# Division steps all on VectorE, two kinds of products more on GpSimd, and new instruction orders in a decoder layer

## What was changed

All eight Newton steps become one VectorE instruction each, so the four `refine` of ScalarE and the four `newton` of GpSimd go. The mixes of batch 1 are done as those of batches 2 and 3: `part(1)` is new on GpSimd, and the three `mix(1, m)` move from VectorE to GpSimd. The products of the last two units (`hide(8)`, `hide(9)`) move from VectorE to GpSimd, for which ScalarE copies those units' second half out of the bank (`copy_up(8)`, `copy_up(9)`). Which tiles' products VectorE takes is dealt anew (`check` 1 to 2, `in` 5 to 3, `boost` 3 to 4, the others stay at 5), the order of the calls is new in all four compute streams, and TensorE's filler products (`fill`) go from 13 to 11.

```diff
         ON_VECTOR = {
-            "check": ((1, 1),),
-            "estimate": ((1, 0), (1, 1), (2, 0), (3, 0), (3, 1)),
-            "in": ((0, 1), (1, 0), (2, 0), (2, 1), (3, 0)),
-            "value": ((1, 1), (2, 0), (2, 1), (3, 0), (3, 1)),
-            "timed": ((1, 0), (1, 1), (2, 0), (2, 1), (3, 1)),
-            "boost": ((0, 1), (1, 1), (3, 1)),
+            "check": ((2, 1), (3, 1)),
+            "estimate": ((0, 0), (1, 1), (2, 0), (2, 1), (3, 0)),
+            "in": ((1, 0), (2, 0), (2, 1)),
+            "value": ((0, 0), (0, 1), (2, 0), (3, 0), (3, 1)),
+            "timed": ((1, 1), (2, 0), (2, 1), (3, 0), (3, 1)),
+            "boost": ((0, 1), (1, 1), (2, 1), (3, 1)),
         }
-        POOL_NEWTON = ((0,0),(1,0),(2,0),(3,0))
+        POOL_NEWTON = ()
-        POOL_UNITS = (0, 1, 2, 3, 4, 5, 6, 7)
+        POOL_UNITS = (0, 1, 2, 3, 4, 5, 6, 7, 8, 9)
-        POOL_MIXES = (2, 3)
+        POOL_MIXES = (1, 2, 3)
@@ GpSimd @@
+            part(1)
+            mix(1, 0)
             check(0, 0)
-            estimate(0, 0)
+            mix(1, 2)
             part(2)
-            newton(0, 0)
+            mix(1, 1)
+            check(0, 1)
+            part(3)
             mix(2, 0)
...
             hide(7)
+            hide(8)
+            hide(9)
             router_rstd(1)
@@ ScalarE @@
             exp_k(0, 0)
+            exp_r(0, 0)
+            log(0, 0)
             scale_shifted(1, 0)
-            exp_r(0, 0)
             scale_shifted(1, 2)
-            log(0, 0)
             inverse(0, 0)
+            exp_k(0, 1)
             scale_shifted(1, 1)
-            exp_k(0, 1)
-            refine(0, 0)
             exp_r(0, 1)
...
@@ VectorE @@
             quotient(0, 0)
-            mix(1, 0)
             weighted(0, 0)
-            mix(1, 2)
             value_scan(0, 0)
             numerator(0, 0)
-            mix(1, 1)
             weight_scan(0, 1)
             denominator(0, 1)
+            estimate(0, 0)
             quotient(0, 1)
             weighted(0, 1)
             value_scan(0, 1)
+            newton(0, 0)
             numerator(0, 1)
...
-            hide(8)
             logits(1)
             own_choice()
             scores(1)
-            hide(9)
...
```

More of the change, by code:

```diff
@@ L426, in router_rstd @@
                     .then_inc(r_rstd_done, 1)
+            part(1)
+            mix(1, 0)
             check(0, 0)
-            estimate(0, 0)
+            mix(1, 2)
             part(2)
-            newton(0, 0)
+            mix(1, 1)
+            check(0, 1)
+            part(3)
             mix(2, 0)
-            check(0, 1)
             estimate(0, 1)
-            part(3)
+            check(1, 0)
             mix(2, 2)
             mix(2, 1)
+            estimate(1, 0)
+            scale_and_shift(0)
+            check(1, 1)
             mix(3, 0)
[L439 to L442, removed]
             cross_in(0, 0)
-            cross_value(0, 0)
             cross_timed(0, 0)
@@ L447, in _ @@
             cross_residual(0, 0)
-            check(2, 0)
-            cross_value(0, 1)
+            mix(3, 2)
+            cross_in(0, 1)
             cross_timed(0, 1)
@@ L452, in _ @@
             cross_residual(0, 1)
+            check(2, 0)
             mix(3, 1)
-            newton(2, 0)
-            check(2, 1)
             own_scale_and_shift()
+            cross_in(1, 1)
             cross_value(1, 0)
-            estimate(2, 1)
+            check(3, 0)
+            cross_timed(1, 0)
+            cross_value(1, 1)
+            scale_and_shift(2)
             cross_boost(1, 0)
-            cross_in(1, 1)
+            hide(0)
             cross_residual(1, 0)
[L462 to L465, removed]
+            hide(1)
+            estimate(3, 1)
+            cross_boost(2, 0)
             cross_residual(1, 1)
-            hide(1)
-            check(3, 1)
-            cross_boost(2, 0)
+            hide(2)
             cross_residual(2, 0)
-            hide(2)
+            cross_value(2, 1)
             scale_and_shift(3)
-            cross_boost(2, 1)
+            hide(3)
             cross_residual(2, 1)
-            hide(3)
             hide(4)
-            cross_timed(3, 0)
+            cross_in(3, 0)
             cross_boost(3, 0)
@@ L726, in _ @@
             square_rows(1)
-            refine(2, 0)
-            square(0, 0)
+            log(2, 1)
             exp_k(3, 0)
             normalise(1)
-            log(2, 1)
             scale_own()
-            copy_x1(1, 0)
             exp_minus_x1(1, 0)
             exp_x1(1, 0)
-            inverse(2, 1)
+            copy_x1(1, 0)
+            copy_x1(1, 1)
             exp_r(3, 0)
             own_moments()
-            copy_x1(1, 1)
             exp_x1(1, 1)
+            exp_minus_x1(1, 1)
+            own_normalise()
             exp_k(3, 1)
[L742 to L745, removed]
+            inverse(2, 1)
             own_copy()
             seed(2)
-            copy_sums(0)
+            exp_r(3, 1)
             log(3, 0)
+            square(0, 0)
+            inverse(3, 0)
+            square(0, 1)
             log(3, 1)
-            A.preload_act_table_set(EXP_TANH)
-            inverse(3, 0)
             row_sums(2)
@@ L755, in _ @@
             square_rows(2)
+            A.preload_act_table_set(EXP_TANH)
             copy_up(0)
             tanh(0)
+            normalise(2)
+            tanh(1)
             inverse(3, 1)
             copy_up(1)
-            tanh(1)
-            normalise(2)
-            refine(3, 0)
+            exp_minus_x1(2, 0)
             exp_x1(2, 0)
+            copy_x1(2, 0)
             exp_x1(2, 1)
-            exp_minus_x1(2, 0)
-            copy_x1(2, 0)
             exp_minus_x1(2, 1)
@@ L770, in _ @@
             copy_up(2)
+            square(1, 0)
+            tanh(2)
+            copy_sums(0)
             copy_up(3)
-            tanh(2)
-            square(1, 0)
-            square(1, 1)
             tanh(3)
@@ L778, in _ @@
             square_rows(3)
+            square(1, 1)
+            copy_up(4)
             tanh(4)
+            normalise(3)
+            copy_up(5)
+            copy_sums(1)
+            tanh(5)
+            exp_x1(3, 0)
+            exp_minus_x1(3, 0)
             square(2, 0)
-            copy_sums(1)
-            copy_up(4)
-            normalise(3)
+            square(2, 1)
             keep_y(0)
[L785 to L788, removed]
+            exp_minus_x1(3, 1)
+            exp_x1(3, 1)
+            copy_up(6)
+            copy_x1(3, 0)
+            copy_sums(2)
+            tanh(6)
             keep_y(1)
[L790 to L793, removed]
+            copy_up(7)
             copy_x1(3, 1)
-            tanh(6)
-            exp_x1(3, 1)
-            copy_sums(2)
+            keep_y(2)
             tanh(7)
-            keep_y(2)
-            copy_up(7)
-            gate_exp(0)
             square(3, 0)
-            square(3, 1)
             tanh(8)
             keep_y(3)
+            copy_up(8)
+            gate_exp(0)
+            square(3, 1)
             tanh(9)
+            copy_up(9)
+            keep_y(4)
             copy_sums(3)
-            keep_y(4)
             keep_y(5)
+            keep_y(6)
             gate_exp(1)
-            keep_y(6)
             keep_y(7)
@@ L1025, in _ @@
             out_project(1, 1)
-            gate_means()
             project(2, 1, 1)
             project(3, 0, 0)
+            gate_means()
+            fill(0, 1)
             project(3, 2, 0)
-            fill(0, 7)
-            fill(0, 4)
             turn(1, 0)
@@ L1036, in _ @@
             project(3, 0, 1)
+            fill(0, 5)
+            fill(0, 7)
             project(3, 2, 1)
+            own_back()
             project(3, 1, 1)
-            own_back()
-            fill(0, 6)
-            route(0)
             out_project(2, 0)
             out_project(2, 1)
-            turn_sums(0)
+            fill(0, 0)
+            route(0)
             unit(0)
@@ L1047, in _ @@
             unit(2)
-            fill(1, 3)
             turn(2, 0)
+            unit_down(0)
             turn(2, 1)
+            unit_down(1)
             unit(3)
-            unit_down(0)
-            unit_down(1)
             out_project(3, 0)
             out_project(3, 1)
-            route(1)
[L1057 to L1062, removed]
+            turn_sums(0)
+            unit_down(2)
+            unit(4)
+            fill(1, 0)
+            fill(1, 1)
+            unit(5)
+            route(1)
             turn(3, 0)
             turn(3, 1)
-            unit_down(3)
+            turn_sums(1)
             unit(6)
             route(2)
-            unit_down(4)
+            unit_down(3)
             turn_sums(2)
             unit(7)
-            fill(3, 1)
+            unit_down(4)
             unit(8)
+            unit_down(5)
             unit(9)
-            unit_down(5)
+            unit_down(6)
             route(3)
-            unit_down(6)
+            unit_down(7)
             turn_sums(3)
```

(96 more changed lines are left out.)

24 lines of the change are left out of this document (11 added, 13 removed).

## The computation

```python
# first attention
xx = q_shift_1d(x)                         # a quarter of channels from t-1, a quarter from t+1
k, v, r = [(x*m + xx*(1-m)) @ W.T for m, W in ...]
# scan over t:  out = (a + exp(u+k)*v) / (b + exp(u+k));  a = a*ew + exp(k)*v;  b = b*ew + exp(k)
x = layernorm(x + (sigmoid(r) * wkv) @ Wo.T)
# second attention, scan over t, kk = x, vv = context
# out = A + exp(u+kk)*(vv*B + max(t-1, 0));  A = ed*A + exp(kk)*vv;  B = eg*B + exp(-kk)
x = layernorm(x + out)
# 8 experts + shared: each (silu(x@g.T) * (x@up.T)) @ down.T; an expert's output is kept for the
# tokens that chose it, times wmean, the mean weight of that expert over all tokens
x = layernorm(x + experts + shared)
```

## Where the time went without the edit

| what | us |
|---|---|
| time, median of 2 runs (134.55 to 134.89) | 134.72 |
| profiled execution: own time / span of its slowest core | 134.84 / 133.1 |
| TensorE matmul busy in the span | 116.9 (88%) |
| VectorE busy | 112.7 (85%) |
| ScalarE busy | 88.6 (67%) |
| GpSimd busy | 75.7 (57%) |
| granted TensorE clock of the cores, mean | 0.937 to 0.96 |

### Its profile

The page is one execution under the profiler, slowest core; times in us unless marked ns, Lnnn a source line. Parts: engine busy times, 40 slices in busy tenths (PEclk is TensorE's granted clock), DMA queues, the critical chain, the costliest instruction groups (busy, mean ns, idle before and its releaser), DMA issues.

```text
span 133.1 us, 1883 instructions; the slowest of 8 cores (129.3 to 133.1 us)
## 1 busy us (share of the span) xinstructions
PE 116.9 (88%) x540; PEld 78.1 (59%) x540; DVE 112.7 (85%) x203; ACT 88.6 (67%) x227; POOL 75.7 (57%) x81
## 2 busy tenths in 40 slices
PE   7999999999999899659998978999689968968970
PEld 7864444448545384256457857787568746637850
DVE  1648999597397999989999999899969999998952
ACT  3116827564989889588999989979599334532700
POOL 7100487999144699984574974908994992130011
PEclk9999888888899999968999999999999999999599
DMA  2999999999500040040000040000000000000002
GB/s 75 239 246 258 347 314 353 353 329 301 195 0 0 0 158 2 4 154 0 0 0 5 0 158 0 2 0 5 2 0 0 0 0 0 5 0 0 0 0 79
DMA packets 5145, 11.93 MB, mean 90 GB/s; under 512 B 1168, under 2 KB 2448, under 8 KB 4752
## 3 DMA queue, kind: packets, MB, share of 16 engines
q1 hardware_dynamic: 4848, 11.68, 27.6%
q10 hardware_dynamic: 288, 0.14, 0.4%
HBM read 11.55 MB, written 0.26 MB: 89 GB/s over the span
## 4 chain that ended last, share of the span: by engine, by line
PE 31%; DVE 26%; ACT 17%; issue 11%; POOL 7%; DMA 4%; POOLq 1%; SPq 0%; ACTq 0%; DVEq 0%
PE bank L832 12%; PE bank L834 11%; DVE bank L1119 6%; DMA x<-x_turned 4%; PE bank L862 3%; ACT x L580 3%; PE bank L872 2%; POOL rstd L367 2%; DVE ekv L1185 1%; ACT xenk L597 1%; ACT x L571 1%; ACT bank L615 1%; DVE total L1406 1%; ACT x_turned L604 1%; ACT x L559 1%
## 5 line engine op out<-in xcount | busy, mean ns | idle before, releaser
L832 PE MATMUL bank<-x,wk 128*128 128x512 f32 x48 | 26.8, 641 | 0.0
L834 PE MATMUL bank<-mixed,wk 128*128 128x512 f32 x48 | 26.3, 632 | 0.0
L949 PE MATMUL bank<-x_turned,gu 128*128 128x256 f32 x80 | 19.0, 384 | 2.1 <-DVE gated L1249 2.1
L949 PEld LDWEIGHTS bank<-x_turned,gu 128*128 128x128 f32 x80 | 14.6, 190 | 4.9 <-DVE gated L1249 2.9
L834 PEld LDWEIGHTS bank<-mixed,wk 128*128 128x128 f32 x48 | 9.7, 202 | 12.8 <-issue 12.5
L862 PE MATMUL bank<-wo,ekv 128*128 128x256 f32 x64 | 15.5, 398 | 1.0 <-ACT bank L615 0.9
L331 POOL TENSOR_TENSOR er<-er,inv 128x512 f32<-128x512 f32 x7 | 9.7, 1391 | 11.5 <-ACT inv L543 11.5
L832 PEld LDWEIGHTS bank<-x,wk 128*128 128x128 f32 x48 | 9.6, 208 | 9.7 <-issue 9.6
L862 PEld LDWEIGHTS bank<-wo,ekv 128*128 128x128 f32 x64 | 12.4, 198 | 4.7 <-ACT bank L615 2.5
L964 PE MATMUL bank<-dn,hidden 128*128 128x256 f32 x40 | 10.9, 396 | 2.9 <-DVE total L1262 1.1
L1119 DVE TENSOR_TENSOR_SCAN bank<-bank,ek 128x512 f32<-128x512 f32 x8 | 9.8, 1228 | 2.6 <-ACT ek L511 2.2
(11 more groups left out here) (163 smaller groups left out, 271.3 us busy)
## 6 DMA issues: line engine op xcount, KB each, us to landing
x<-x_turned SPq DMA_DIRECT2D x11, 256.0 KB, 7.1
gu<-gate_up SPq DMA_DIRECT2D x1, 2560.0 KB, 17.7
ctx<-ctx_turned SPq DMA_DIRECT2D x4, 512.0 KB, 5.9
rows<-x_rows SPq DMA_DIRECT2D x3, 512.0 KB, 8.0
dn<-down SPq DMA_DIRECT2D x1, 1280.0 KB, 20.9
wk<-w_kvr SPq DMA_DIRECT2D x5, 128.0 KB, 5.9
wo<-w_o SPq DMA_DIRECT2D x1, 256.0 KB, 7.2
out<-total SPq DMA_DIRECT2D x2, 128.0 KB, 1.7
```

The source lines that it names most:

```text
L832: pe.matmul(bank[:, :], wk[:, m, j, 1, :], x_in(b, 2), start=True, stop=False)
L834: pe.matmul(bank[:, :], wk[:, m, j, 0, :], mixed[:, b % PARITY, m, :], start=False, stop=True)\
L949: last = pe.matmul(kvr_banks[u % 2][:, g * OWN:(g + 1) * OWN], gu[:, k, u, g, :], x2_turned[:, k, :], start=g == 0 and k == 0, stop=k == J ...
```

## Measured

The kernel now needs 1.1% more time.

The changed kernel takes 136.44 us (median; 135.48 to 136.80) where the kernel before takes 134.68 us (134.22 to 135.70) beside it. The ratio is 1.0113, 95% interval [1.0086, 1.0140]: slower by 1.1%, or 1.5 us. The ratios in this document are taken from the runs in which the chip was not in its slower state, so they can differ a little from the quotient of two medians (here 1.013).

A forecast was written before the change was run, and what follows sets the result against it. TensorE was taken to bound the kernel up to 40 us, later VectorE with ScalarE close behind. 134.7 + 1.2 (start) - 1.6 (full stage) - 0.7 (tail) = 133.6 us, 8 times in 10 between 131.3 and 136.6 us.

The forecast's parts named there:

- the full stage: Where VectorE is full, ScalarE close behind: ScalarE's relief, fewer hand-overs and new orders bring -1.6 us net of added VectorE work.
- The start: Batch 1's first projection: input 2.0 us late, TensorE loses about 3 us of issue, part comes back, +1.2 us left.
- the hoped-for rise of the clock: TensorE at the start: its granted clock of 0.81 has room to rise after a pause, winning back part of the loss.
- the terms 3.6, 2.2 and 0.8 us: VectorE's load in the full stage: four more Newton steps 3.6 us, against mixes 2.2 us and unit products 0.8 us gone.
- The tail: The end of the kernel, taken as VectorE's alone: two unit products of 0.416 us leave the path, -0.7 us.

## Afterwards

### Why the prediction was wrong

The main cause of the measured outcome is a pause of TensorE near the end, after which its granted clock fell to 0.50 on seven of eight cores while the last expert products were still to come. With four filler products (TensorE products whose result nothing reads) put into that pause and nothing else changed, the kernel took 133.62 us, 0.9941 of the kernel before, where the changed kernel stands at 1.0113; so the fall of the clock costs 1.7%, about 2.3 us, more than the whole loss. The forecast was 134.7 + 1.2 - 1.6 - 0.7 = 133.6 us (131.3 to 136.6 us), 0.8% faster; the sign was wrong, though the range held the 136.44 us. Two things failed: the term of -1.6 us for the full stage, and the clock at the end, for which the sum had no term.

- **The start, +1.2 us forecast: measured 0.** I took the matmul at 13.79 us for the first projection of batch 1 and had its input 2.0 us late. It is batch 0's fourth projection; batch 1's first reads its input at 19.6 us, 4.3 us after GpSimd's addition ends at 15.3 us. TensorE has no pause from 10 to 40 us in either kernel, and the last projection of batch 1 ends 28.1 us after the first projection of all begins in both. The durations I used were near (the addition was forecast to end at 15.8 us), and the place in the order was not counted: two matmul groups for each of six projections per batch. With no pause there was nothing for the hoped-for rise of the clock to act on: it is 0.81 from 20 to 30 us in both kernels.
- **The full stage, -1.6 us net: measured +1.1 us.** At the end of the second attention the changed kernel is 1.1 us later (105.5 against 104.4 us, medians of the cores), and 1.7 us later on cores whose clock did not fall to 0.50 near 58 us (105.3 against 103.6 us). The -1.6 us was an estimate of what the relief of ScalarE, the hand-overs that go and the new orders bring, with no row behind its size. VectorE's load grew by 1.7 us (mean of the cores) rather than 0.5 us (the terms 3.6, 2.2 and 0.8 us give 0.6), and that balance took the unit products off a second time, as they are the tail's term too. What the load is made of: a VectorE product of two tiles in SBUF takes 0.68 us alone, but one that starts while GpSimd works on full tiles ends about 0.55 us after GpSimd does, up to 1.77 us after its own start. Together with two small instructions told below, such meetings cost VectorE 2.1 us per core before and 4.1 us after, more than its load grew; the Newton steps have 0.8 and 2.2 us of it. The 1.8 us that ScalarE was spared (2.6 us of refinements for 0.8 us of copies) brought no earlier end: its exponentials for the second attention's last batch end 1.7 us earlier, which VectorE, full, turned into nothing. That these meetings are the cause of the 1.1 us is read from the traces; no run removed them.
- **The tail, -0.7 us: measured -0.6 us.** From the end of the second attention to the second round's choice it is 8.9 us before and 8.3 us after. With the two products of the last units put back on VectorE in the new order, fillers in place, the kernel lost 1.8%, since a late product then delays TensorE's next product and ScalarE's copy of that, and behind the copy stands the exponential of the scores that VectorE's choice waits for; the step's worth hangs on the order around it.
- **Missing: the clock at the end.** The prediction spoke of the clock at the start only, although the kernel before already ran at 0.50 at 123 to 126 us on its slowest core. The tail was summed as if it were VectorE's alone, while TensorE has two jobs on that path: the choice sums that `mean_weights` waits for, and the expert products of the second tile. Against the kernel before they cost 0.3 us up to `mean_weights` (VectorE's step that takes those sums) and 0.8 us from `combine` (its sum over the first half's experts) to the last moments, against the changed kernel with fillers 0.6 and 1.0 us (medians); on the core that ended last, the first eight expert products took 3.62 us instead of 1.97 us. The sum of these measured terms, 0 + 1.1 - 0.6 + 0.3 + 0.8 = +1.6 us, is the difference of the median cores (125.8 against 124.2 us), near the 1.5 us of the ratio.

The kernel before has the same weakness in small: with four fillers in its own pauses (0.8 and 0.7 us) it took 0.9953 of its time. With fillers in both, the two kernels take the same time (0.9953 and 0.9941), so the strongest rival, that the change's added work (VectorE busy +1.7 us, GpSimd +2.1 us) alone makes it slower, fell. The work is not free, though. In every profiled execution the clock was 0.50 for 3.4 us near 58 us on some of the cores. Those without that fall, with fillers in both kernels, end 0.8 us later in the changed kernel (123.9 against 123.1 us after the first projection begins): 1.6 us are lost up to the end of the second attention and half of it is gained back behind it. The cores with it end at 124.4 to 125.1 us in the kernel before and at 123.7 to 124.1 us in the changed one. They are the slowest cores of the kernel before, so the times come out level. That this fall is what makes them slow is read from which cores have it; no run took it away. What made the pause is less settled. With the last unit's down product moved back ahead of TensorE's two sums of the first round of choices, the pause only moved behind them (1.5 us), and the kernel took 1.0099 of the kernel before. The kernel before got the fall on all eight cores when a pause of 2.2 us was made at the same place (1.0133), though the late product has a share in that. Which of the new orders first opened the pause was not isolated and stays open.

The trace bears out one rule of the Trainium skill, on the page "TensorE: Matmul & The Clock Gate", section "Part 1: The HAM clock gate": activity is what releases the throttle, and the idle state is the 1.2 GHz one. By that rule work put into a pause should help to hold the full clock; here TensorE was busy 1.51 of 3 us ahead of the fall and 2.55 of 3 us with fillers, where the clock stayed at 1.00. One core of the changed kernel kept its clock through the same pauses, so the fall is not certain on a given core.

The two small VectorE instructions cost 0.9 us more than before, on every core. Two lines of the changed kernel and the one that answers to the second in the kernel before show the larger; a GpSimd product of unit 7, which was GpSimd's before as well, runs from 110.32 to 111.05 us:

```profile
110.32 0.73 POOL L411 TENSOR_TENSOR hidden<-gated,half_up 128x256 f32<-128x256 f32 x1 [1.02 <-DVE gated L1247]
110.39 0.77 DVE L1287 TENSOR_TENSOR score<-score,bias 128x96 f32<-128x96 f32 x1
```

```profile
110.59 0.26 DVE L1289 TENSOR_TENSOR score<-score,bias 128x96 f32<-128x96 f32 x1
```

The same addition of 96 columns takes 0.26 us alone and 0.77 us here, ending 0.1 us after the GpSimd product. The variance of the first round did the same beside unit 6's product, 0.60 us against 0.17 us. Both meetings come from the new order and not from the products that moved. VectorE was busy 6.93 of the 7 us from 104 us on, so there was no slack to take them up.

### What to carry to other kernels

Before a change of order near the end is judged, look at what TensorE does in the microseconds before its last work that something waits for: here a pause of 1.3 us was worth 2.3 us, and four unread products bought them back. When a timeline is read for "when is this input needed", count the instructions of the line up to the one that reads it; the first instance after a time is often another tile's. An engine that gets less work gives time only where the next engine was waiting for it. A VectorE instruction with two inputs in SBUF, a small one above all, is best not started while GpSimd works on full tiles. And two kernels with the same time are not thereby equal: look at the cores one by one, since different cores can set the time for different reasons.

### What the runs showed of the hardware

- The granted clock fell to 0.50 on seven of eight cores in the changed kernel's profile after a pause of 1.3 us at 118 us, with others of 1.6 us at 108 us and 0.6 us at 113 us ahead, and on one of eight cores in the kernel before, whose cores all had pauses of 0.3, 0.8 and 0.7 us in the last stretch. The same pauses leave some cores of one execution at full clock and others not. So does the pause of 2.0 to 2.7 us near 55 us: the clock fell to 0.50 behind it on 16 of the 32 cores of the two kernels and their two forms with fillers. In the kernel before these cores end the second attention 104.5 to 105.4 us after the first projection begins and the others 103.6 to 104.4 us; in the changed kernel with fillers both end it at 105.0 to 105.3 us.
- VectorE beside GpSimd: the attentions' products and sums of 128x512 with two inputs in SBUF, the Newton step among them, ended 0.55 to 0.67 us after GpSimd's instruction when they started while GpSimd worked on 256 or 512 columns. So it was in all 40 such meetings of the kernel before and all 72 of the changed kernel, and they took 0.68 to 1.77 us. With no GpSimd instruction beside them the Newton steps took 0.67 to 0.69 us. When the GpSimd instruction was one on a few columns (the moments and the `pow` of a layer norm or of the router, up to 2.7 us long), all 128 that started beside it kept to 0.67 to 0.69 us. Of each kind one, from the changed kernel:

```profile
20.66 1.27 POOL L331 TENSOR_TENSOR er<-er,inv 128x512 f32<-128x512 f32 x1
20.74 1.74 DVE L1183 SCALAR_TENSOR_TENSOR ekv<-er,ekv 128x512 f32<-128x512 f32 x1
21.89 1.72 POOL L337 TENSOR_TENSOR x<-x 128x512 f32<-128x512 f32 x1
...
107.02 2.28 POOL L425 TENSOR_TENSOR r_rstd<-r_var,halves 128x12 f32<-128x12 f32 x1
...
107.99 0.67 DVE L1213 TENSOR_TENSOR xenk<-xenk,tm 128x512 f32<-128x512 f32 x1
```

The Newton step began 0.08 us after GpSimd's product and ended 0.55 us after it, a little less than its own 0.68 us. The Trainium skill, page "SBUF — State Buffer", section "SBUF: two separate sides", says that a VectorE instruction with two SBUF inputs and a GpSimd one that reads SBUF hold the shared port pair in turn, whoever starts first for its whole length. The meetings with full tiles agree with that nearly, 0.55 us against 0.68 us; the addition of 96 columns ended 0.1 us after GpSimd's product, less than its own 0.26 us. The 128 meetings with the `pow` and its neighbours, which read SBUF too, do not, and there the measurement stands.
